# A three-stage pipelined layer: engine loops replaced by straight code, with finer signals and some work moved between engines

## The diff under test

The loops and the three special orders are gone. Each engine has one list of steps with a lag, and walks it with constants for all 16 tiles; `wide` itself and its place before `ao` stay (`w_pe`, `w_act`, `w_dve`). Gate and up products signal apart: the next gate product waits for the first VectorE product (`gsilu_done`), the next up product for the second (`gu_prod`). The key mask (three operations) and the epsilon additions go from DVE to POOL; the two copies of the PV result go from DVE to ACT. The last two expert tiles no longer use a second pair of banks.

```diff
-ORDER = ["kv", "trm", "lg", "trb", "qc", "gu0", "kt", "qup0", "bc", "gu1", "tr0", "qup1", "xp", "gu2", "dn0",
...
+ORDERS = {
+    "tensor": "kv:1 tra:1 trm:3 lg:3 trb:2 qc:1 ga0:3 up0:3 kt:1 q0:1 q1:1 bc:2 ga1:3 up1:3 tr0:3 q2:1 q3:1 xp:2 "
+              "ga2:3 up2:3 dn0:3 tr1:3 z:2 ga3:3 up3:3 tr2:3 s0:1 dn1:3 tr3:3 s1:1 ga4:3 up4:3 dn2:3 dec:2 pt00:1 "
+              "pt01:1 dn3:3 ga5:3 up5:3 tr4:3 pt10:1 pt11:1 xh:2 gr:2 dn4:3 ga6:3 up6:3 pv0:1 pv1:1 tr5:3 scan:2 "
+              "ga7:3 up7:3 tr6:3 yT:2 dn5:3 so:2 tr7:3 w_pe:1 ao:1 dn6:3 dn7:3",
...
-            with eng.Fori(3, T - 1) as n:
-                run(n, True, True, True)
...
+        def run_order(engine, steps):
+
+            order = [(name, int(lag)) for name, lag in (step.split(":") for step in ORDERS[engine].split())]
+            for n in range(T + max(lag for _, lag in order)):
+                for name, lag in order:
+                    if 0 <= n - lag < T:
+                        steps[name](n - lag)
...
-            def gate_up(g):
+            def gate(g):
...
-                    elif not attention_over(t):
-                        pe.wait_ge(gu_prod, t * G + g)
...
+                        pe.wait_ge(gsilu_done, t * G + g)
+                    for c in range(DC):
+                        ins = mm(ps_g[:, 0:GW], xnT[:, 2, c, :], w1_sb[:, c, g * GW:(g + 1) * GW],
+                                 start=(c == 0), stop=(c == DC - 1))
+                    ins.then_inc(gate_done, 1)
+                return run
+
+            def up(g):
+                def run(t):
+                    reuse(pe, gu_prod, t * G + g)
...
+            def o_copy(b):
+                def run(t):
+                    act.wait_ge(pv_done, t * NB + b + 1)
+                    fn(oT[:, :, b, :], ps[:, b, :].rearrange("p (j l) -> p j l", j=NP_), ACT.Copy)\
+                        .then_inc(o_copied, 1)
...
-            def rsqrt(k, t, ready, done):
+            def rsqrt(k, src, t, ready, eps_done, done):
                 pool.wait_ge(ready, t + 1)
+                gp.tensor_scalar(var_eps[:, k:k + 1], src, LN_EPS, None, ALU.add).then_inc(eps_done, 1)
+                pool.wait_ge(eps_done, t + 1)
                 gp.tensor_tensor(rstd[:, k:k + 1], var_eps[:, k:k + 1], const("half"), ALU.pow).then_inc(done, 1)
...
+            def mask_(t):
+                reuse(pool, masked, t * NB)
+                gp.tensor_tensor(mask[:], const("key_no").unsqueeze(1).to_broadcast([P, NB, KEYS]),
+                                 seg_f[:, t * NB:(t + 1) * NB].unsqueeze(2).to_broadcast([P, NB, KEYS]),
+                                 ALU.subtract).then_inc(mask_step, 1)
...
-            def pv(t):
-                for b in range(NB):
-                    dve.wait_ge(pv_done, t * NB + b + 1)
-                    v.tensor_copy(oT[:, :, b, :], ps[:, b, :].rearrange("p (j l) -> p j l", j=NP_))\
-                        .then_inc(o_copied, 1)
...
```

More of the change, by code:

```diff
@@ L105, in constants @@
     return out, key_tables, key_row
-ORDER = ["kv", "trm", "lg", "trb", "qc", "gu0", "kt", "qup0", "bc", "gu1", "tr0", "qup1", "xp", "gu2", "dn0",
[3 rows of a table removed]
[L117 to L127, removed]
+ORDERS = {
[15 rows of a table added]
+}
 def build(nc, xt, ctxT, seg, consts, key_tables, key_row, params, w_dq, w_qr, w_uqT, w_ukT, w_kvc, w_kvcT, w_kr,
@@ L317, in build @@
         bc_done = sem("dt_bc_done")
-        pad_copied = sem("pad_copied")
+        pad_bc = sem("pad_bc_copied")
+        pad_x = sem("pad_x_copied")
         dt_raw = sem("dt_biased")
@@ L499, in _ @@
             load(2)
[L500 to L505, removed]
+            load(3)
+            for n in range(4, T):
+                store(n - 4)
+                load(n)
+            for n in range(T - 4, T):
+                store(n)
             sp.wait_ge(s_store, 16 * T)
@@ L586, in kv, with tra @@
                 ins.then_inc(kv_done, 1)
+            def tra(t):
+                reuse(pe, x1_ready, t)
                 transpose_in(0, t, ps[:, 0, D:])
@@ L595, in kt @@
             def kt(t):
+                pe.wait_ge(k_lat, t + 1)
                 pe.wait_ge(k_rot, t + 1)
+                pe.wait_ge(ln_T[0], t + 1)
                 for b in range(NB):
@@ L599, in kt, with q_up @@
                 ins.then_inc(kt_done, 1)
-            def q_up(pair):
+            def q_up(n):
                 def run(t):
[L603 to L613, removed]
+                    if n == 0:
+                        pe.wait_ge(qc_copied, t + 1)
+                    elif n == 1:
+                        pe.wait_ge(kt_copied, t + 1)
+                    else:
+                        pe.wait_ge(q_parts, t * 12 + 3 * (n - 1))
+                    for hh in range(HG):
+                        ins = mm(ps[:, 1 - n % 2, hh * P:(hh + 1) * P], wq_sb[:, HG * n + hh, :], qcT[:],
+                                 start=True, stop=True)
+                    ins.then_inc(qup_done, 1)
                 return run
@@ L637, in run, with p_transpose @@
                     ins.then_inc(score_done, 1)
-                    if isinstance(t, int) and t == 0:
+                    if t == 0:
                         value_products(b)
                 return run
-            def p_transpose(b):
+            def p_transpose(b, half):
                 def run(t):
+                    pe.wait_ge(prob_done, t * NB + b + 1)
                     if b == 0:
@@ L646, in run, with pv @@
                     else:
[L647 to L653, removed]
-                return run
-            def pv(t):
-                pe.wait_ge(pt_copied, t * 4 + 4)
-                for b in range(NB):
+                        pe.wait_ge(pt_copied, t * 4 + half + 1)
+                    for j in range(4):
+                        ins = nc.tensor.transpose(ps[:, half, j * P:(j + 1) * P], probs[:, b, 4 * half + j, :], ident)
+                    ins.then_inc(pt_done, 1)
+                return run
+            def pv(b):
+                def run(t):
+                    pe.wait_ge(pt_copied, t * 4 + 3 + b)
                     for e in range(2):
@@ L712, in xh_, with gram_ @@
                 ins.then_inc(xh_tr, 1)
+            def gram_(t):
+                pe.wait_ge(xbc_done, t * 3 + 3)
                 pe.wait_ge(decay_exp, t + 1)
@@ L762, in run @@
                         pe.wait_ge(lg_copied, t + 1)
-                    elif not attention_over(t):
-                        pe.wait_ge(gu_prod, t * G + g)
-                    elif g == 1:
-                        pe.wait_ge(x1_ready, T)
-                        pe.wait_ge(gu_prod, t * G)
-                    else:
[L769 to L774, removed]
+                    else:
+                        pe.wait_ge(gsilu_done, t * G + g)
[3 more added lines that the diff above has]
+                    ins.then_inc(gate_done, 1)
+                return run
+            def up(g):
+                def run(t):
+                    reuse(pe, gu_prod, t * G + g)
+                    for c in range(DC):
+                        ins = mm(ps_u[:, 0:GW], xnT[:, 2, c, :], v1_sb[:, c, g * GW:(g + 1) * GW],
+                                 start=(c == 0), stop=(c == DC - 1))
+                    ins.then_inc(up_done, 1)
                 return run
@@ L798, in down @@
                 return run
[L800 to L807, removed]
+            steps = {"w_pe": wide, "kv": kv, "tra": tra, "qc": qc, "kt": kt, "ao": attn_out, "trb": trb, "bc": bc, "xp": xp,
+                     "z": z, "dec": decay_, "xh": xh_, "gr": gram_, "scan": scan_, "yT": scanT, "so": scan_out,
+                     "trm": trm, "lg": lg}
+            for n in range(4):
+                steps[f"q{n}"] = q_up(n)
+            for b in range(NB):
+                steps |= {f"s{b}": score(b), f"pt{b}0": p_transpose(b, 0), f"pt{b}1": p_transpose(b, 1),
+                          f"pv{b}": pv(b)}
             for g in range(G):
-                steps |= {f"gu{g}": ("m", gate_up(g)), f"tr{g}": ("m", h_transpose(g)), f"dn{g}": ("m", down(g))}
-            turns(pe, lambda n, a, s, m: run_order(steps, n, a, s, m))
+                steps |= {f"ga{g}": gate(g), f"up{g}": up(g), f"tr{g}": h_transpose(g), f"dn{g}": down(g)}
+            run_order("tensor", steps)
         @block.scalar
@@ L868, in kv, with tra @@
                    ACT.Copy).then_inc(k_lat, 1)
+            def tra(t):
+                act.wait_ge(kv_done, t + 1)
                 copy_T(0, t, ps[:, 0, D:])
@@ L877, in kt, with q_up, exps @@
                 fn(kT[:], ps[:, 0, 0:NB * P].rearrange("p (b k) -> p b k", b=NB), ACT.Copy).then_inc(kt_copied, 1)
-            def q_up(pair):
+            def q_up(n):
                 def run(t):
-                    for n in (2 * pair, 2 * pair + 1):
-                        act.wait_ge(qup_done, t * 4 + n + 1)
-                        reuse(act, score_done, t * NB)
-                        fn(qT[0:KVC, :, HG * n:HG * n + HG, :].rearrange("p b h l -> p h b l"),
```

(182 more changed lines are left out.)

85 lines of the change are left out of this document (34 added, 51 removed), and 14 rows, old and new, of tables (ORDER, ORDERS).

## What the kernel has to compute

```python
def attention(q, ctx, seg_id):                 # H, HD = 16, 128; KVC, QC, R = 64, 96, 64
    kv_c = ctx @ W_kvc;  q_c = q @ W_dq
    scores = (q_nope . k_nope + rope(q_rope) . rope(k_rope)) * scale
    good = (k_ids <= seg_id) & (k_ids >= seg_id - 8)
    attn = softmax(where(good, scores, -1e30))
    return (attn @ v) @ W_o

def scan(x):                                   # 8 heads of 64, state 64, 4 taps
    z, xBC, dt = split(x @ W_in.T);  dt = softplus(dt + dt_bias)
    xBC = silu(conv4(xBC))
    h[t] = h[t-1] * exp(dt * A) + dt * B[t] * x[t];  y = h . C + D * x
    y = y * silu(z);  y = y * rsqrt(mean(y * y) + 1e-5) * norm_w
    return y @ W_out.T

def experts(x):                                # E = 32, top 8, F = 96
    w = top8_normalised(softmax(x @ wg.T))
    return sum_e w[:, e] * ((silu(x @ w1[e]) * (x @ v1[e])) @ w2[e])

x = x + attention(layernorm(x), ctx, seg_id)
x = x + scan(layernorm(x))
x = x + experts(layernorm(x))
```

## Where the time went without the edit

| | before |
|---|---|
| median of 3 runs | 1134.48 us (1130.11 to 1134.72) |
| profiled execution, its own time | 1130.91 us |
| its span | 1128.7 us |
| PE busy | 1030.5 us (91%) |
| DVE busy | 805.7 us (71%) |
| ACT busy | 417.6 us (37%) |
| POOL busy | 272.4 us (24%) |
| granted PE clock, mean | 0.983 |
| chain of work that ended last | PE 46%, DVE 32%, issue 13%, ACT 7% |

### Profiler output for the unedited kernel

The page is one execution under the profiler, slowest core; times in us unless marked ns, Lnnn a source line. Parts: engine busy times, 40 slices in busy tenths (PEclk is TensorE's granted clock), DMA queues, the critical chain, the costliest instruction groups (busy, mean ns, idle before and its releaser), DMA issues.

```text
span 1128.7 us, 17837 instructions
## 1 busy us (share of the span) xinstructions
PE 1030.5 (91%) x5606; PEld 756.6 (67%) x5606; DVE 805.7 (71%) x1863; ACT 417.6 (37%) x1250; POOL 272.4 (24%) x293
## 2 busy tenths in 40 slices
PE   6667999899999999999999999999999999998998
PEld 5465667667676767767676776767667676766666
DVE  4486876849687695968769587786958777694632
ACT  1324342514335352532525244252524425252321
POOL 0103131222313122231312214131221313122221
PEclk9888999999999999999999999999999999999999
DMA  9330000000000000000000000000000000000000
GB/s 353 152 131 4 18 1 26 1 25 0 0 23 0 23 0 23 0 0 23 0 23 0 23 0 0 23 0 23 0 19 4 0 23 0 10 0 2 6 5 6
DMA packets 13254, 27.42 MB, mean 24 GB/s; under 512 B 3425, under 2 KB 9761, under 8 KB 12577
## 3 DMA queue, kind: packets, MB, share of 16 engines
q1 hardware_dynamic: 13216, 26.94, 6.8%
HBM read 24.84 MB, written 2.10 MB: 24 GB/s over the span
## 4 chain that ended last, share of the span: by engine, by line
PE 46%; DVE 32%; issue 13%; ACT 7%; DVEq 1%; POOL 1%; DMA 0%; ACTq 0%; SPq 0%; POOLq 0%
DVE q_rotary L1200 11%; PE ps_y L795 9%; DVE conv L1302 7%; PE ps_g L772 7%; PE ps_u L772 6%; PE ps L669 5%; ACT probs L893 3%; PE ps L660 3%; DVE gu L1373 3%; PE ps L743 2%; PE ps_t L785 2%; DVE probs L1216 2%; PE ps L611 2%; PE ps L728 2%; PE ps L635 1%
## 5 line engine op out<-in xcount | busy, mean ns | idle before, releaser
L1050 POOL TENSOR_TENSOR h<-gu,e_w 128x384 f32<-128x384 f32 x128 | 107.4, 839 | 494.3 <-DVE gu L1377 494.3
L772 PE MATMUL ps_g<-w_sb,xnT 128*128 128x384 f32 x480 | 183.2, 505 | 16.2 <-DVE gu L1377 15.2
L795 PE MATMUL ps_y<-w_sb,hT 128*128 128x256 f32 x768 | 188.7, 386 | 0.6 <-ACT hT L977 0.6
L772 PE MATMUL ps_u<-v_sb,xnT 128*128 128x384 f32 x480 | 174.4, 486 | 0.0
L795 PEld LDWEIGHTS ps_y<-w_sb,hT 128*128 128x128 f32 x768 | 141.9, 192 | 25.2 <-ACT hT L977 0.8
L970 ACT ACTIVATE g_th<-ps_g 128x384 f32<-128x384 f32 x120 | 58.2, 485 | 242.3 <-PE ps_u L772 242.3
L1200 DVE TENSOR_TENSOR q_rotary<-ps,c_sb 32x512 f32<-32x512 f32 (+1 forms) x192 | 133.0, 693 | 9.6 <-ACT qT L884 4.1
L772 PEld LDWEIGHTS ps_u<-v_sb,xnT 128*128 128x128 f32 x480 | 91.5, 191 | 64.1 <-issue 1.1
L772 PEld LDWEIGHTS ps_g<-w_sb,xnT 128*128 128x128 f32 x480 | 85.5, 195 | 69.9 <-DVE gu L1377 32.4
L1373 DVE SCALAR_TENSOR_TENSOR gu<-g_th,ps_g 128x384 f32<-128x384 f32 x120 | 66.0, 550 | 88.6 <-ACT g_th L970 88.2
L1302 DVE SCALAR_TENSOR_TENSOR conv<-xpad,p_sb,conv 128x128 f32<-128x128 f32 x240 | 120.4, 569 | 0.1
(11 more groups left out here) (158 smaller groups left out, 1472.4 us busy)
## 6 DMA issues: line engine op xcount, KB each, us to landing
w_sb<-w SPq DMA_DIRECT2D x2, 3072.0 KB, 18.6
ctx_sb<-ctxT SPq DMA_DIRECT2D x16, 256.0 KB, 2.7
v_sb<-v SPq DMA_DIRECT2D x1, 3072.0 KB, 19.0
x_in<-xt SPq DMA_DIRECT2D x16, 128.0 KB, 2.1
x_res<-xt SPq DMA_DIRECT2D x16, 128.0 KB, 2.0
w_sb<-w_o SPq DMA_DIRECT2D x1, 2048.0 KB, 9.4
out<-x SPq DMA_DIRECT2D x16, 128.0 KB, 1.7
win_sb<-w_in SPq DMA_DIRECT2D x1, 1160.0 KB, 11.8
```

The costliest lines, as they stand in the source:

```text
L772: ins = mm(bank[:, 0:GW], xnT[:, 2, c, :], w[:, c, g * GW:(g + 1) * GW], start=(c == 0), stop=(c == DC - 1))
L795: ins = mm(ps_y[:, 0:D], hT[:, g % 2, c, :], w2_sb[:, g * GC + c, :], start=(g == 0 and c == 0), stop=(g == G - 1 and c == GC - 1))
L1050: gp.tensor_tensor(h[:, g % 2, :].rearrange("p (e f) -> p e f", e=EG), gu[:, g % 2, :].rearrange("p (e f) -> p e f", e=EG), e_w[:, g * EG: ...
```

## Timing with the edit

The edit cost 1.4% of the run time.

The changed kernel takes 1149.23 us (median of 4 runs, 1146.87 to 1150.65) against 1134.36 us before (4 runs). The ratio is 1.0138, with a 95% interval of 1.0117 to 1.016: it is slower by about 15 us. The profiled execution after (1149.32 us) is close to its median, that of before (1130.91 us) is one of its quickest, so their spans lie 18.8 us apart and not 15.

The account below looks back on a forecast made before the run. The prediction took PE (busy 91%) to bound the kernel and summed 1134.5 + 21 - 2 + 1, about 1154 us. It forecast 1153 us, 1134 to 1166 eight times in ten, with 0.70 for slower by over 0.5%.

Parts of the forecast that it names:

- A wait behind the skipped block in every turn, 11 new turns (4 to 14) at 2 us, 21 us in all: Before `ao`, past the skipped `wide` block: instructions not at hand in straight code, about 2 us per turn, 21 us.
- Little from the finer signals, since TensorE waits at the transposes instead: At the gate products: bank freed about 0.55 us earlier, but PE's gain there should be waited at the convolved input's transposes.
- The moves to GpSimd and ScalarE take nothing off the path: Mask, epsilon additions and PV copies run near the turn's ends, where DVE has slack, outside its almost unbroken stretch.
- 2 us gained from moves and constants, 1 us lost at the end: Moves and straight-code constants together give 2 us over the run; losing second banks in closing turns costs perhaps 1 us.

## Review

### Why the prediction was right

The forecast was 1153 us, and the changed kernel took 1149.2, about 15 us more than before. The main cause is straight code around a long skipped block: behind the jump TensorE waits until its instructions are there. With TensorE's skipped block alone taken out of the changed kernel it took 1130.9 us; with the block cut to a few instructions, test and jump kept, 1132.2; with the loops of the kernel before merely written out, and nothing else changed, that kernel took 1146.5 us instead of 1134.2. In the profiled execution of the changed kernel TensorE stood 21.6 us in front of the attention output product, against 5.9 us before.

*A wait behind the skipped block in every turn, 11 new turns (4 to 14) at 2 us, 21 us in all.* The mechanism was right: a loop that comes round moved no instructions at all, straight code fetches them, and each wait ends 2.3 to 2.9 us after a 16 KB block of TensorE's code has started to move. That it is the length of the jump was not in the prediction. The size was off in two ways, and it is luck that they partly cancel. "In straight code every turn passes there the first time" is true, but not every turn waits: six of the 11 did, and the other five went through without a gap. Where a turn waited it took more than 2 us: 2.11 to 2.94, 15.0 us in the six. The other turns add little, since the wait before the product in turn 15 (2.46 us in the kernel before) is gone and those in turns 0 to 3 grew by 3.1 us; the net is 21.6 - 5.9 = 15.7 us, not 21. That a written-out turn need not wait in full stood in the trace of the kernel before: its turns 0 to 2 are straight code and had 0, 0.20 and 1.23 us of this wait. In the turns that escape, the block of code starts to move as the product starts, and the product runs on without it; that this depends on where the code falls in such blocks fits, but no run moved the code to test it.

*Little from the finer signals, since TensorE waits at the transposes instead.* Right in what it comes to, and only in part in where. The gate waits fell from 15.2 to 4.5 us, and none of it shows in the length of a turn (65.62 us undisturbed, 65.57 before). But the transposes' wait took back only 2.4 us (22.2 to 24.6); two waits for GpSimd, which the prediction did not name, rose from 8.4 to 25.8 us together (softmax weights and the experts' `h`). The VectorE stretch from the first query rotation to the transposes sets the pace, and it went from 36.28 to 36.54 us. In it the second product of an expert group now starts 0.64 to 0.66 us after the first, against 0.58 to 0.59 before; it has one wait more, and there are four such pairs in the stretch. Together they make 0.26 us; that the added wait is the cause was not tested.

*The moves to GpSimd and ScalarE take nothing off the path.* Right: VectorE was busy 49 us less, and an undisturbed turn is no shorter for it.

*2 us gained from moves and constants, 1 us lost at the end.* Written out, the kernel before has undisturbed turns of 65.36 us instead of 65.57 in its loop, so the constants gave about 0.2 us a turn; with the finer signals and moves a turn is back at 65.62 us. So this term is about zero and not a gain. The last two expert turns, without their second banks, show no loss: from the router product of the last tile but one to the end it is 84.2 us after (1063.33 to 1147.5) and 84.4 before (1044.26 to 1128.7).

### What to carry to other kernels

Before a loop is written out, look for runtime branches in its body: a long block that is skipped cost nothing that shows in a loop whose code stays at hand, and here 2 to 3 us in half of the 16 turns of straight code, on the engine that can least afford it. Turns of a kernel that are already written out, and the first pass of a loop, show at least part of that price before the change is made; look for idle time that waits for nothing, just behind a jump. And where a wait is shortened inside a stretch that another engine paces, look for the place where it comes back.

### What the runs showed of the hardware

The wait depended on how far a jump goes, of which two lengths were run: over a block of 92 matmuls and transposes TensorE stood for up to 2.94 us, over a handful of instructions it showed no wait (1149.23 against 1132.21 us). It can also come a few instructions behind the jump, in the middle of a row of matmuls that need nothing more (in one turn of the written-out kernel before, three of the 16 ran, then 1.90 us of nothing). A loop with this block in its body moved no instruction packet in nine turns, the same turns in straight code 65. Code that was fetched straight on did not hold TensorE up: without the block 45 packets of 16 KB were moved on its queue in the whole run, and the waits for nothing at the product were gone; with the block there were 66, and one started 2.3 to 2.9 us before the end of each of its ten waits.

The Trainium skill ("Runtime: NRT & Kernel Launch", section "Instruction fetch mechanics") gives such stalls as a reason to prefer full unrolling. The runs show a case where unrolling alone loses: the kernel before, written out with its block, took 1.0099 of the looped kernel's time. The changed kernel, straight code with moves and signals besides, took 1.0138 with the block, 0.9984 with the block cut short but its branch kept, and 0.9976 with the block gone.
